# Masked attention scores on two 64-row tiles, reciprocals turned ahead of the values, time-step sums and products on GpSimd, and B rows spread one turn sooner

### What does this kernel compute?

```python
# layer 0: a selective scan over 128 tokens, 256 channels, 16 states
dt = softplus(dt_low @ W_dt.T + b_dt)
dA = exp(dt_t[..., None] * A)
dBx = dt_t[..., None] * B_t[:, None, :] * x_t[..., None]
h = dA * h + dBx
y = einsum('bdn,bn->bd', h, C_t)
# three attentions of 16 heads of 8 features: keys are a context of 120 rows (x0, x1) or x itself (s1)
scores = einsum('bhqd,bhkd->bhqk', qh, kh) * scale
attn = softmax(scores, axis=-1)
out = einsum('bhqk,bhkd->bhqd', attn, vh)
# order of the stages
x = LN(x + mamba(x)); x = LN(x + xattn0(x, ctx)); x = LN(x + moe_top2_of_8(x))
x = LN(x + attn1(x)); x = LN(x + xattn1(x, ctx)); x = LN(x + ffn_quantized(x))
```

### Which lines change?

Scores: a matmul contracts 64 features (rows 0 to 63 or 64 to 127) in place of 128, placed by `tile_position`; `k_exp` holds 8 masked copies in place of 16, since one copy serves a head of the upper and one of the lower half. Quads are taken in the order 0, 2, 1, 3, scores are issued in pairs, and they have four PSUM banks in place of three; the attention's outputs share one bank and the turned reciprocals move to `P_X`, with the waits that this needs. The transpose of the reciprocals stands ahead of the values and its copy inside ScalarE's exponentials, as does the logarithm of the LayerNorm. The first mask of s1 is all on VectorE. The sums `dt` and products `u` of the next group go from VectorE to GpSimd, whose loop over groups is unrolled. In the scan, a B row whose state follows one of GpSimd's is spread a turn sooner.

```diff
@@ -66,7 +66,8 @@
...
-NS, NP, NT = 3, 4, 2
+NS, NP, NT = 4, 4, 2
+QUAD_OF = (0, 2, 1, 3)
...
@@ -143,7 +144,7 @@
...
-        k_exp = [sb(f"k_exp{i}", [128, HEADS, LEN]) for i in range(2)]
+        k_exp = [sb(f"k_exp{i}", [128, 2 * HQ, LEN]) for i in range(2)]
...
@@ -198,22 +199,22 @@
...
-        S = [ps[:, i, :] for i in (4, 5, 0)]
+        S = [ps[:, i, :] for i in (4, 5, 0, 3)]
...
-        O = [ps[:, 2, :], ps[:, 3, :]]
-        O_PV, O_R, O_PROJ = ([o[:, i * 128:(i + 1) * 128] for o in O] for i in (0, 1, 3))
+        O = [ps[:, 2, i * 128:(i + 1) * 128] for i in range(4)]
+        O_PV, O_R, O_PROJ = O[0:2], P_X, O[3]
...
-            shape, heads = [128, HEADS // parts, keys], slice(part * HEADS // parts, (part + 1) * HEADS // parts)
+            shape, heads = [128, 2 * HQ // parts, keys], slice(part * 2 * HQ // parts, (part + 1) * 2 * HQ // parts)
...
@@ -264,7 +266,8 @@
...
-        PART_BC, DELTA, DELTA_X = (2, 6, 10, 14), (18, 22), (26, 30)
+        PART_BC = (2, 6, 10, 14)
+        DELTAS = {4: (0, 0), 5: (0, 1), 6: (1, 0), 7: (1, 1)}
...
@@ -472,8 +475,9 @@
...
-                    if (1 if before is None else len(SPREAD)) <= n + 1 < STATE and n + 1 in DVE_STATES:
-                        spread_bc(g, n + 1)
+                    ahead = n + 1 if n + 1 in DVE_STATES else n + 2
+                    if (1 if before is None else len(SPREAD)) <= n + 1 < STATE and n in DVE_STATES:
+                        spread_bc(g, ahead)
...
@@ -526,22 +530,23 @@
...
                 def scores(k):
-                    i, q = divmod(k, QUADS)
+                    i, r = divmod(k, QUADS)
                     a, s = chain[i // SG], i % SG
                     keys = ATTN[a]["keys"]
-                    if q == 0:
+                    if r == 0:
                         after_seq(pe, chain, g, "q", i)
-                    if k < QUADS // 2 and a == "s1":
-                        pe.wait_ge(at[a, "km0"], g * (QUADS // 2) + k + 1)
-                    elif q % 2 == 0:
-                        pe.wait_ge(at[a, "km"], km_count(chain, g, i, q // 2))
+                    if i == 0 and a == "s1":
+                        pe.wait_ge(at[a, "km0"], g * PAIR + r // PAIR + 1)
+                    elif r == 0:
+                        pe.wait_ge(at[a, "km"], km_count(chain, g, i))
+                    top, masked = 64 * (QUAD_OF[r] // 2), slice(r // PAIR * HQ, (r // PAIR + 1) * HQ)
                     if k >= NS:
                         after_step(pe, chain, g, "e", k - NS)
-                    elif k >= 1 and following is not None and chain != ["x0"]:
+                    elif 1 <= k <= HALVES and following is not None and chain != ["x0"]:
                         pe.wait_ge(m_abs, following * 2 + k)
-                    nc.tensor.matmul(S[k % NS][:, 0:HQ * keys], q_T[:, s * LEN:(s + 1) * LEN],
-                                     k_exp[s % 2][:, q * HQ:(q + 1) * HQ, 0:keys],
-                                     start=True, stop=True).then_inc(at[a, "s"], 1)
+                    nc.tensor.matmul(S[k % NS][:, 0:HQ * keys], q_T[top:top + 64, s * LEN:(s + 1) * LEN],
+                                     k_exp[s % 2][top:top + 64, masked, 0:keys], start=True, stop=True,
+                                     tile_position=(top, 0)).then_inc(at[a, "s"], 1)
 
...
@@ -560,29 +565,37 @@
...
-                        after_seq(pe, chain, g, "r", i - 2)
+                        after_seq(pe, chain, g, "oT", i - 2)
...
-                                                  prob_T[q][0:keys, h_, :], start=(h_ == 0), stop=(h_ == HQ - 1),
+                                                  prob_T[QUAD_OF.index(q)][0:keys, h_, :], start=(h_ == 0), stop=(h_ == HQ - 1),
...
-                    nc.tensor.transpose(O_R[i % 2], r_tok[i % 2][:, :, :].rearrange("p h d -> p (h d)"),
+                    if i >= 2:
+                        l, s = ATTN[chain[(i - 2) // SG]]["layer"], (i - 2) % SG
+                        pe.wait_ge(xT_ready[l], g * SG + s + 1)
+                    if i >= 1:
+                        after_seq(pe, chain, g, "v", min(i + 1, SG * len(chain) - 1))
+                    nc.tensor.transpose(O_R, r_tok[i % 2][:, :, :].rearrange("p h d -> p (h d)"),
...
-                    nc.tensor.matmul(O_PROJ[i % 2], o_T[i % 2][:, :], W(f"{a}_wo"),
+                    if i >= 1:
+                        after_seq(pe, chain, g, "r", i - 1)
+                    nc.tensor.matmul(O_PROJ, o_T[i % 2][:, :], W(f"{a}_wo"),
...
+                    after_seq(pe, chain, g, "rT", min(i + 1, SG * len(chain) - 1))
...
@@ -597,22 +610,24 @@
...
-                for k in range(NS - 1):
+                for k in range(PAIR):
...
-                    for delay, work in ((TURN_R, transpose_r), (PROJECT_O, out_proj), (TURN_X, transpose_seq)):
+                    for delay, work in ((PROJECT_O, out_proj), (TURN_X, transpose_seq)):
...
-                    if k + NS - 1 < steps:
-                        scores(k + NS - 1)
+                    if k % PAIR == 0 and k + PAIR < steps:
+                        for ahead in range(PAIR):
+                            scores(k + PAIR + ahead)
...
+                        transpose_r(i)
...
@@ -838,12 +853,16 @@
...
-                    a, (i, q) = chain[k // STEPS], divmod(k, QUADS)
+                    a, (i, q) = chain[k // STEPS], (k // QUADS, QUAD_OF[k % QUADS])
...
+                        if h_ == HQ - 1 and due(k, SEED, chain) is not None:
+                            log_of(due(k, SEED, chain))
+                        if h_ == 1 and due(k, TURN_R, chain) is not None:
+                            copy_r(due(k, TURN_R, chain))
...
@@ -851,13 +870,16 @@
...
-                    nc.scalar.copy(r_T[i % 2][:, :], O_R[i % 2]).then_inc(at[chain[i // SG], "rT"], 1)
...
-                def seed(i):
...
+                    nc.scalar.copy(r_T[i % 2][:, :], O_R).then_inc(at[chain[i // SG], "rT"], 1)
...
+                def log_of(i):
...
+                def seed(i):
...
+                    l, s = ATTN[chain[i // SG]]["layer"], i % SG
...
@@ -889,10 +911,14 @@
...
+                    elif due(k, SEED, chain) is not None:
+                        log_of(due(k, SEED, chain))
...
-                    for delay, work in ((TURN_R, copy_r), (SEED, seed), (TURN_X, copy_x)):
+                    if k >= steps and due(k, TURN_R, chain) is not None:
+                        copy_r(due(k, TURN_R, chain))
+                    for delay, work in ((SEED, seed), (TURN_X, copy_x)):
...
@@ -1134,8 +1160,8 @@
...
-                    for quarter in range(QUADS // 2):
-                        nc.vector.tensor_tensor(*masked_k(0, quarter, QUADS, ATTN["s1"]["keys"]), ALU.mult).then_inc(at["s1", "km0"], 1)
+                    for half in range(2):
+                        nc.vector.tensor_tensor(*masked_k(0, half, 2, ATTN["s1"]["keys"]), ALU.mult).then_inc(at["s1", "km0"], 1)
...
@@ -1224,9 +1250,8 @@
...
-                        for when, work in ((PART_BC, part_bc), (DELTA, delta), (DELTA_X, delta_x)):
-                            if k in when:
-                                work(following, when.index(k))
+                        if k in PART_BC:
+                            part_bc(following, PART_BC.index(k))
...
@@ -1343,20 +1368,30 @@
...
-            def attention(chain, g):
...
-                for i in range(SG * len(chain)):
+            def delta(g, j):
+                pool.wait_ge(m_pos, g * 2 + j + 1)
+                pool.wait_ge(m_log, g * 2 + j + 1)
+                nc.gpsimd.tensor_tensor(dt[:, j, :], dt[:, j, :], sp[:, j, :], ALU.add).then_inc(m_dt, 1)
...
+            def delta_x(g, j):
+                pool.wait_ge(m_dt, g * 2 + j + 1)
+                nc.gpsimd.tensor_tensor(u[:, j, :], dt[:, j, :], xconv[:, j, :], ALU.mult).then_inc(m_u, 1)
...
+            def attention(chain, g, following=None):
...
+                first = int(chain[0] == "s1")
+                for i in range(first, SG * len(chain)):
...
-                    if i == 0 and a == "x0":
+                    if i == 0:
...
-                    if i == 0 and a == "s1":
-                        pool.wait_ge(at[a, "km0"], g * (QUADS // 2) + QUADS // 2)
...
-                    for half in range(int(i == 0 and a == "s1"), 2):
-                        nc.gpsimd.tensor_tensor(*masked_k(s, half, 2, ATTN[a]["keys"]), ALU.mult).then_inc(at[a, "km"], 1)
-                    if i == 0:
+                    nc.gpsimd.tensor_tensor(*masked_k(s, 0, 1, ATTN[a]["keys"]), ALU.mult).then_inc(at[a, "km"], 1)
+                    if following is not None and i in DELTAS:
+                        work, j = DELTAS[i]
+                        (delta, delta_x)[work](following, j)
+                    if i == first:
...
@@ -1375,11 +1410,11 @@
...
-            with pool.Fori(0, GROUPS) as g:
+            for g in range(GROUPS):
...
-                attention(["s1", "x1"], g)
+                attention(["s1", "x1"], g, g + 1 if g + 1 < GROUPS else None)
...
@@ -1425,7 +1460,7 @@
...
```

(15 more changed lines are left out.)

### What does the profiler show before the change?

How to read it: one execution, slowest core, us unless ns; L and a number is a source line. 1 busy time by engine, 2 the same in 40 slices (tenths; PEclk the granted TensorE clock), 3 DMA queues, 4 the chain that set the end, 5 groups by cost and what they waited for, 6 DMA issues and landing times.

```text
span 896.7 us, 14756 instructions
## 1 busy us (share of the span) xinstructions
PE 775.6 (86%) x4374; PEld 419.5 (47%) x4374; DVE 700.8 (78%) x1666; ACT 525.2 (59%) x2216; POOL 417.4 (47%) x295
## 2 busy tenths in 40 slices
PE   5678999999778799999878799999977889799974
PEld 2223565566323355556523355646632346455642
DVE  0788785799989776689999867679988978578871
ACT  2533575699643285499844366579854338339852
POOL 2497513444387441364268551444338743246400
PEclk9698999999999899999999999999999999799995
DMA  5332000002031100000222100000213100000000
GB/s 223 108 86 56 13 1 1 4 1 76 13 100 55 36 1 1 4 1 2 78 59 83 46 13 1 1 4 2 77 35 83 48 12 1 1 1 1 1 2 12
DMA packets 14523, 30.14 MB, mean 34 GB/s; under 512 B 1776, under 2 KB 2160, under 8 KB 14320
## 3 DMA queue, kind: packets, MB, share of 16 engines
q1 hardware_dynamic: 14448, 29.24, 11.0%
HBM read 27.92 MB, written 1.31 MB: 33 GB/s over the span
## 4 chain that ended last, share of the span: by engine, by line
PE 47%; DVE 29%; ACT 12%; issue 8%; POOL 3%; DVEq 0%; POOLq 0%; ACTq 0%
PE ps L542 11%; DVE h L1072 10%; PE ps L553 6%; ACT prob L847 5%; PE ps L566 5%; PE ps L637 4%; PE ps L464 4%; DVE d_bx L1061 3%; POOL hc L1343 3%; PE ps L380 3%; PE ps L663 2%; DVE prob_T L1152 2%; PE ps L434 2%; DVE n_max L1144 2%; DVE res L1275 2%
## 5 line engine op out<-in xcount | busy, mean ns | idle before, releaser
L847 ACT ACTIVATE prob<-ps,n_max 128x120 f32<-128x120 f32 (+1 forms) x768 | 268.9, 390 | 12.2 <-DVE n_max L1144 12.2
L1358 POOL TENSOR_TENSOR k_exp<-k_T,const_w 128x960 f32<-128x960 f32 (+1 forms) x92 | 167.1, 1838 | 175.3 <-ACT k_T L795 67.9
L542 PE MATMUL ps<-k_exp,q_T 128*128 128x480 f32 (+1 forms) x384 | 192.9, 587 | 0.8 <-DVE k_exp L1138 0.6
L1343 POOL TENSOR_TENSOR hc<-h,c_s 128x512 f32<-128x512 f32 x124 | 156.3, 1281 | 63.8 <-DVE h L1072 63.8
L847 ACT ACTIVATION_READ_ACCUMULATOR prob<-ps,n_max 128x1 f32 x768 | 179.6, 234 | 0.0
L464 PE MATMUL ps<-hc,const_w 128*128 128x512 f32 x248 | 137.5, 669 | 38.4 <-POOL hc L1343 37.6
L1144 DVE TENSOR_REDUCE n_max<-ps 128x4 f32<-128x480 f32 (+1 forms) x192 | 127.7, 665 | 40.7 <-PE ps L542 38.3
L1072 DVE TENSOR_TENSOR_SCAN h<-ps,d_bx 128x512 f32<-128x512 f32 x128 | 151.3, 1211 | 0.0
L553 PEld LDWEIGHTS ps<-const_w,prob 128*120 128x120 f32 (+1 forms) x768 | 87.6, 138 | 119.4 <-ACT prob L847 82.9
L767 ACT ACTIVATE ps<-dt,neg_a 128x508 f32<-128x508 f32 x128 | 87.0, 686 | 96.3 <-DVE h L1072 95.6
L1152 DVE COPY prob_T<-ps 120x512 f32<-120x512 f32 (+1 forms) x192 | 130.9, 682 | 11.7 <-PE ps L553 7.8
(11 more groups left out here) (151 smaller groups left out, 1024.6 us busy)
## 6 DMA issues: line engine op xcount, KB each, us to landing
c_s<-bc_rows SPq DMA_DIRECT2D x64, 256.0 KB, 3.2
b_s<-bc_rows SPq DMA_DIRECT2D x16, 256.0 KB, 4.4
rest_w<-rest_w_dram SPq DMA_DIRECT2D x1, 2761.0 KB, 11.2
x_pad<-x_pad_dram SPq DMA_DIRECT2D x4, 262.0 KB, 3.2
x<-x_tok_dram SPq DMA_DIRECT2D x4, 256.0 KB, 2.7
out_dram<-x SPq DMA_DIRECT2D x4, 256.0 KB, 2.0
mamba_w<-mamba_w_dram SPq DMA_DIRECT2D x1, 818.0 KB, 4.5
u<-conv_rep_dram SPq DMA_DIRECT2D x1, 512.0 KB, 5.3
```

The lines of the kernel that those rows point to most:

```text
L542: nc.tensor.matmul(S[k % NS][:, 0:HQ * keys], q_T[:, s * LEN:(s + 1) * LEN], k_exp[s % 2][:, q * HQ:(q + 1) * HQ, 0:keys], start=True, sto ...
L847: ex = nc.scalar.activation(prob[k % NP][:, h_, 0:keys], S[k % NS][:, h_ * keys:(h_ + 1) * keys], ACT.Exp, bias=n_max[k % NP][:, h_:h_ + 1 ...
L1343: nc.gpsimd.tensor_tensor(hc[i % (2 * NM)][:, :], h[n % NM][:, j, :], c_s[n % NCS][:, :], ALU.mult).then_inc(m_hc, 1)
L1358: nc.gpsimd.tensor_tensor(*masked_k(s, half, 2, ATTN[a]["keys"]), ALU.mult).then_inc(at[a, "km"], 1)
```

### How long did it take before?

| | |
|---|---|
| median of 3 runs | 896.62 us (895.41 to 898.45) |
| profiled execution | 899.04 us |
| its span | 896.7 us |
| mean granted TensorE clock | 0.951 |
| TensorE matmul busy | 775.6 us (86%), 4374 instructions |
| TensorE weight load busy | 419.5 us (47%) |
| VectorE busy | 700.8 us (78%), 1666 instructions |
| ScalarE busy | 525.2 us (59%), 2216 instructions |
| GpSimd busy | 417.4 us (47%), 295 instructions |

### What was predicted before the run?

TensorE was taken to bound attention, VectorE and ScalarE after the change. Gains of 14 (attention pace) + 5 (starts, waits) + 5 (time-step work) + 8 (scan) = 32 us, less about 2, gave 896.6 - 30 = 866.6 us; range 846 to 889.

### What happened to the run time?

The kernel now needs 1.1% more time.

The change makes the kernel slower: 907.17 us median of 4 runs (905.72 to 908.67) against 897.30 us of 4 runs of the kernel before on the same chip, a ratio of 1.0112 with a 95% interval of 1.0082 to 1.0142. The profiled execution took 908.61 us, its span is 906.4 us, and the mean granted TensorE clock fell from 0.951 to 0.938.

What follows compares the result with a forecast made beforehand.

Steps and rivals of the forecast that it cites:

- Two score matmuls on different row halves overlap: Attention scores on TensorE: two matmuls on different row halves run together, expected because the values' 1536 32-column passes average 34 ns.
- A pair costs about one, so that up to half of 192.9 us comes back: Attention scores (L542): an overlapping pair costs about one matmul, giving back up to half of 192.9 us.
- Coupling leaves about half of the 6 to 12%, 14 us: Attention: VectorE and ScalarE then bound it, 6 to 12% below today; engine coupling leaves some 4% of 360 us, 14 us.
- Earlier reciprocals would save waits, and values behind them cost about 2 us: Attention: the reciprocals' earlier copy shares a 5 us gain from starts and waits; values waiting for reciprocals cost about 2 us.
- Shorter first scores and half the mask work, with that copy 5 us: Attention starts and waits: shorter first scores, reciprocals' copy before the fourth exponential, half the masks on GpSimd save some 5 us.
- The time-step work off VectorE, 5 us: Time-step sums and products leave VectorE: 685 ns each, four in each of three groups, 8 us, of which 5 count.
- B rows a turn sooner, 8 us: Scan: earlier spreading saves most of VectorE's 4.1 us wait, some 3 us in each of four scans less GpSimd's share: 8.
- The way to a slower kernel: Row halves run serially; bank waits and reciprocals ahead of values add 0.3 us to each of 48 sequences: about 903; slower 0.08.

### Why was the prediction wrong?

The forecast was 867 us, 30 less; measured were 907.2, 10 more. It was wrong in its sign, and most of the distance lies in the three attentions (x0, s1, x1). The main cause of the measured outcome: inside them the freed TensorE time was not turned into a shorter pace (with the reciprocals as before they took 347.0 us by the trace, against 341.5 before the change), while the new order of the reciprocals cost 10.3 us; together the attentions grew by 16.1 us by the traces, where 19 us of gain had been forecast. What the rest brought, 11.4 us from B rows alone, covers only part of it.

**Two score matmuls on different row halves overlap: right.** With the overlap taken away (scores over all 128 rows, each then the sum of two heads' products, all else as changed) the kernel took 928.8 us in place of 907.2, and a pair held TensorE 1.72 us in place of 1.06.

**A pair costs about one, so that up to half of 192.9 us comes back: the size was wrong.** The score passes' own busy time did fall by 80.6 us, but TensorE's as a whole by 26.8 us. The forecast read the overlap from the values, whose 32 column passes stand together, and left out what it costs to go between matmuls of 128 and of 64 rows. The trace of the kernel before already hinted at a price of going to smaller tiles: from the last transposes to the values it shows 0.59 us, where the way from transposes to the next full-height score is 0.44.

```profile
188.07 0.66 PE L553 MATMUL ps<-const_w,prob 128*128 128x128 f32 x4
188.66 1.08 PE L566 MATMUL ps<-prob_T,v_pad 128*32 128x128 f32 x32
...
194.67 0.60 PE L553 MATMUL ps<-const_w,prob 128*128 128x128 f32 x4
195.11 1.02 PE L542 MATMUL ps<-k_exp,q_T 128*128 128x512 f32 x2
```

With one 64-row score a step, and so no overlap, a step of scores and transposes took 1.64 us in place of 1.30, and the kernel 919.1 us (reciprocals as before). For a pair that leaves 0.52 us of saving, not 0.86: over 96 pairs some 50 us of TensorE's time rather than 83.

**Coupling leaves about half of the 6 to 12%, 14 us: this step failed.** With the reciprocal part as before the change, so with the pairs and the overlap but without the new order, the attentions took 347.0 us (108.2, 125.3 and 113.5) against 341.5 before, and the kernel 896.8 us, level with before at a ratio of 1.0008. TensorE was busy for 82 to 87% of the stretches of 112 to 124 and 190 to 210 us in place of 100%, and yet the pace of a sequence in x1 was 7.41 us against 7.45, and in x0 7.60 against 7.39. The forecast took a busy TensorE for most of what held VectorE and ScalarE at 86 to 94%. By the traces both also stand in loops with it: a pair of 1.06 us ahead of the transposes replaces 0.86 us there at every even step, and what is saved lies at the odd steps, where TensorE then waits for exponentials (45.5 us of waits after the change, 39 of them at odd steps, against 10.8 before). With the pairs moved behind the transposes of odd steps the kernel took 954.2 us with the same work, so the place matters; but its granted clock fell too, from 0.942 to 0.897, and no run parts the two. That the other engines' work now bears on the pace can be seen in the last group, which has no next group to prepare. With the reciprocals as before it took 7.78 us from the last sequence of s1 to the first of x1, where the other three took 8.63, with ScalarE's logarithm of 0.70 us for the next group between two sets of exponentials. Before the change all four groups took 7.87 there. Work that had cost nothing beside a full TensorE now cost some 3 us in all, the next sequence included; which engine's part of it does so is not separated. The Trainium skill says in TensorEngine Tiling (Array Packing), PSUM Bottleneck, that tiling speeds up TensorE and not the copies out of PSUM, which may become the limit after a fourfold speedup. Here two tiles stand side by side and not four, and VectorE's 18.80 of 20.00 us beside TensorE's 16.99 points the same way.

**Earlier reciprocals would save waits, and values behind them cost about 2 us: wrong.** The wait of `o_T` for the reciprocals' copy, 9.0 us, did go, but a wait of 12.3 us for the values took its place, and VectorE's `prob_T` copies waited 17.3 us for the values in place of 3.6. With the part put back `o_T` waited 12.3 us for the copy again, so nothing was won there. With that whole part put back alone, the changed kernel fell from 907.2 to 896.8 us; some 3 of these 10 us may be the clock's, as told below. Putting back only the order on TensorE made it 938.3, since ScalarE then waited 88.7 us in the middle of its exponentials; putting back the order and the copy, but not the turn's own place in PSUM, gave 909.2. The three edits belong together, and only all of them undone show the price. The forecast also took the copy to stand ahead of the fourth exponential; in the diff it stands ahead of the second, and the logarithm of the LayerNorm ahead of the fourth.

**Shorter first scores and half the mask work, with that copy 5 us: mostly not so.** The first scores were not shorter: in the first group the first row maximum of x0 starts 1.06 us after its score in place of 0.85. The mask did fall from 167.1 to 81.2 us of GpSimd's time, but scores had waited only 0.8 us in all for masks before. What did become shorter is the way from the scan to x0's first row maximum, by 5.6 us, of which the earlier B rows alone gave 1.3; the ways out of x0 and x1 took 5.1 us more.

**The time-step work off VectorE, 5 us: no gain to be seen.** It takes 1270 ns on GpSimd. The trace of the kernel before bounds what it had cost in the attentions: the three groups that prepare a next one took 7.24 us between the third and fourth sequence of x1, the last group 6.74, and all other paces agree within 0.1, so 1.5 us in all. On the way to the next scan the earlier B rows alone gave 1.6 us, and the kernel with single scores, which has both, only 0.7, so no gain shows there either. No run had it alone, and what it is worth stays open.

**B rows a turn sooner, 8 us: right, and somewhat small.** Alone in the kernel before it gave 11.4 us (ratio 0.9864; 8.4 us between the two traces), with VectorE's wait in one scan down from 4.1 to 0.6 us.

**The way to a slower kernel.** The forecast named the new waits on shared banks and the reciprocals ahead of the values as the way to lose, at 0.3 us a sequence, and gave 903 us. The pace did grow by 0.19 to 0.29 us a sequence (7.45 to 7.64 in x1, 7.39 to 7.68 in x0), and undoing the reciprocals' part gave 10.3 us. But it was coupled with row halves that don't overlap, and the outcome came about with halves that do.

**The clock, which the forecast left out.** It is granted at half level (1.2 in place of 2.4 GHz) for 114 us of the changed kernel's records against 90 before. One new stretch lies in the way out of x1, here with the columns of the windows (stretch, length, busy time and count of PE, PEld, DVE, ACT and POOL, granted clock, DMA share, GB/s), and with the values of that time:

```profile
233.00:235.00 2.00, 0.80 (x12) 0.44 (x14) 1.57 (x7) 1.97 (x8) 0.00 (x0) 0.97 0.00 0
235.00:237.00 2.00, 2.00 (x34) 1.44 (x26) 0.38 (x2) 0.15 (x1) 0.00 (x0) 0.50 0.04 8
```

```profile
234.78 1.90 PE L571 MATMUL ps<-prob_T,v_pad 120*32 120x128 f32 x32
```

TensorE had been busy for only 0.80 of 2.00 us ahead of it, and the 32 passes of the last values then took 1.90 us in place of 1.08. The kernel with pairs and the reciprocals as before has 107 us at half level, and with single scores, TensorE busy throughout attention, 89. So part of the freed time was paid back in this way. How much in all no run separates, but inside the attentions the four groups of one trace can be set side by side. The start of s1 in the first group, and then the same place in the second:

```profile
174.00:176.00 2.00, 2.00 (x5) 0.51 (x4) 0.26 (x1) 1.88 (x10) 1.44 (x1) 0.50 0.01 4
389.00:391.00 2.00, 1.36 (x9) 0.47 (x5) 1.33 (x4) 2.00 (x12) 1.85 (x1) 1.00 0.00 0
```

The first group took 7.98 us for its first sequence of s1, the other three 6.78 to 6.79. In x0 three groups ran into the half level and took 7.64 to 7.76 us for the first sequence; the one at full clock took 6.62. That is some 4 us of the 16.1 by which the attentions grew. Before the change no stretch at half level fell into an attention. In the kernel with the reciprocals as before two did, at some 1.6 us.

What stays open: the sum of the parts is -11.4 (B rows) + 10.3 (reciprocals) and a remainder of about +11 us against the measured +9.9. That remainder holds the scores over 64 rows in pairs, the one mask of a sequence, the shared output bank with its waits, the earlier logarithm, the unrolled loop and the time-step work. The switches between row counts, the clock and the preparation of the next group are in it by the traces; no run put the pairs alone into the kernel before.

### What carries over to other kernels?

An engine at 100% beside two at 90% was worth little when relieved here, and all three waited for one another in turn; look at which queue position the saved time leaves from, and whether the others' work there is what ends last. Packing small matmuls on row halves paid for what stood together: count the way in and out of the smaller tile, here 0.34 us for each block between full-height matmuls. Where a last turn of a loop lacks some work, set it beside the others in the same trace: it shows what that work, or a slower clock, costs. A change of several parts hides its good ones; the one with a plain wait in the trace, B rows behind another engine's sums, gave 1.4% by itself.

### What did the runs show of the hardware that had not been expected?

A float32 score matmul over 64 rows costs 0.34 us more than the same columns over 128 rows when its neighbours use all rows: 1.05 us to the next transposes in place of 0.86, and 0.59 us behind the ones ahead of it in place of 0.44. A pair on the two row halves, 4 passes of 512 columns, holds TensorE 1.06 us up to the next instruction, against 1.72 us over all rows.
